# Matmuls and copies reordered in a one-core hybrid kernel, and two tiles' softmax sums and reciprocals moved from VectorE to GpSimd

**Trace summary.** How to read it: one execution, slowest core, us unless ns; L and a number is a source line. 1 busy time by engine, 2 the same in 40 slices (tenths; PEclk the granted TensorE clock), 3 DMA queues, 4 the chain that set the end, 5 groups by cost and what they waited for, 6 DMA issues and landing times.

```text
span 188.1 us, 2961 instructions
## 1 busy us (share of the span) xinstructions
PE 155.7 (83%) x908; PEld 96.2 (51%) x908; DVE 140.7 (75%) x710; ACT 82.3 (44%) x180; POOL 58.0 (31%) x100
## 2 busy tenths in 40 slices
PE   7799999899998999992999679021976899999994
PEld 2259659799686865531234227010542586544432
DVE  0684697996259992699998999999997467753772
ACT  3572576210547978738994057101100441533200
POOL 8694100275016710150532184524532003000000
PEclk9987999999999999998599999955599999999999
DMA  5950000000000000000000000000000000008911
GB/s 169 404 238 0 3 0 0 2 3 0 0 2 3 3 3 0 0 2 0 3 2 0 0 0 2 0 2 0 3 0 0 0 0 2 3 9 203 216 28 56
DMA packets 2419, 6.40 MB, mean 34 GB/s; under 512 B 209, under 2 KB 977, under 8 KB 2146
## 3 DMA queue, kind: packets, MB, share of 16 engines
q1 hardware_dynamic: 2256, 6.03, 10.5%
q10 hardware_dynamic: 146, 0.17, 0.4%
HBM read 5.91 MB, written 0.29 MB: 33 GB/s over the span
## 4 chain that ended last, share of the span: by engine, by line
PE 35%; DVE 34%; ACT 13%; DMA 9%; issue 4%; POOL 3%; SPq 1%; POOLq 0%; DVEq 0%; ACTq 0%
PE ps L1251 30%; ACT arena L1123 7%; DMA arena<-gate_dram 6%; DVE simr L790 3%; PE ps L1351 3%; DVE candr L809 2%; DVE arena L644 2%; DVE conv_sb L794 2%; DVE conv_sb L787 2%; DMA x_sb<-x 2%; DVE arena L812 2%; DVE arena L804 1%; PE ps L1261 1%; DVE xl L484 1%; DVE arena L821 1%
## 5 line engine op out<-in xcount | busy, mean ns | idle before, releaser
L1251 PE MATMUL ps<-idle_work 128*128 128x512 bf16 (+1 forms) x108 | 32.6, 432 | 7.4 <-DVE arena L821 4.4
L1251 PE MATMUL ps<-arena,w_first 128*32 128x256 f32 (+1 forms) x200 | 20.5, 384 | 4.2 <-ACT arena L1123 4.2
L368 POOL TENSOR_TENSOR rstd<-veps,neg_half 128x2 f32<-128x2 f32 x10 | 7.3, 735 | 49.2 <-DVE veps L478 45.6
L1251 PEld LDWEIGHTS ps<-idle_work 128*128 128x128 bf16 x108 | 10.6, 108 | 22.2 <-issue 8.0
L1123 ACT ACTIVATE arena<-qrep,kcol 128x256 f32<-128x256 f32 x52 | 21.0, 494 | 0.2
L374 POOL TENSOR_TENSOR wprod<-wprod 128x256 f32<-128x256 f32 x20 | 14.2, 732 | 18.1 <-DVE wprod L662 18.1
L1251 PEld LDWEIGHTS ps<-arena,w_first 128*32 128x32 f32 (+1 forms) x200 | 13.4, 145 | 9.6 <-ACT arena L1123 5.3
L1251 PE MATMUL ps<-xlT,w_moe 128*128 128x512 f32 x36 | 16.1, 597 | 0.0
L662 DVE TENSOR_TENSOR wprod<-ps,win_w 128x640 f32<-128x640 f32 x20 | 15.6, 816 | 0.4 <-PE ps L1351 0.2
L1251 PE MATMUL ps<-w_first,wprod 128*128 128x128 f32 x100 | 12.8, 277 | 0.0
L395 POOL TENSOR_TENSOR arena<-conv_sb 128x64 f32<-128x64 f32 (+5 forms) x28 | 7.2, 297 | 17.8 <-DVE conv_sb L794 17.8
(11 more groups left out here) (250 smaller groups left out, 318.8 us busy)
## 6 DMA issues: line engine op xcount, KB each, us to landing
arena<-gate_dram SPq DMA_DIRECT2D x4, 512.0 KB, 8.3
w_moe<-pack_moe SPq DMA_DIRECT2D x1, 1728.0 KB, 10.4
w_peer<-pack_peer SPq DMA_DIRECT2D x1, 1057.5 KB, 6.7
w_conv<-pack_conv SPq DMA_DIRECT2D x1, 280.0 KB, 4.0
x_sb<-x SPq DMA_DIRECT2D x1, 256.0 KB, 3.8
out<-x1T SPq DMA_DIRECT2D x2, 128.0 KB, 1.7
w_mid<-pack_mid SPq DMA_DIRECT2D x1, 232.0 KB, 4.0
w_first<-pack_first ACTq DMA_DIRECT2D x1, 167.0 KB, 3.6
```

What stands on the lines that cost most here:

```text
L368: nc.gpsimd.tensor_tensor(rstd[:, tiles], veps[:, tiles], neg_half[:, tiles], ALU.pow).then_inc(s["ln_rstd"], 1)
L1251: return nc.tensor.matmul(out, lhsT, rhs, start=start, stop=stop)
```

**Timings so far.**

| what | before |
|---|---|
| median of 3 runs | 189.74 us (189.72 to 190.2) |
| profiled execution, its own time / span in the trace | 189.81 / 188.1 us |
| busy: TensorE / VectorE / ScalarE / GpSimd | 155.7 / 140.7 / 82.3 / 58.0 us |
| chain that ended last: TensorE / VectorE / ScalarE / GpSimd | 35% / 34% / 13% / 3% |
| GpSimd power of 128x2 (L368), mean of 10 | 735 ns |
| GpSimd idle before it takes up the third tile's pair sums at 118.38 us | 2.76 us |
| ScalarE copies of the third and fourth tiles' similarities (L1164) | 2.04 us for four, from 110.11 us |
| ScalarE offset pieces of the first half (L1045 to L1047), start and end | 22.14 and 23.87 us |

**Task.**

```python
# deformable convolution: depthwise conv, layer norm, gelu, then offsets and mask
x1 = gelu(layernorm(depthwise(x, dw_w) + dw_b))
offset = x1 @ off_w + off_b
mask = softmax((x1 @ mask_w + mask_b).reshape(N, H, W, G, P), -1)
...
# linear attention: numerators and their norm
wv = einsum('bnm,bmc,bn->bcn', Q, KV, 1.0 / einsum('bnm,bm->bn', Q, K.sum(-1) + EPS))
...
# additive attention
h = tanh(q[:, :, None, :] + k[:, None, :, :] + bt)
...
# product-key layer, 8 heads, 64 keys a side
sim = einsum('pbnhd,hkpd->pbnhk', q, keys)
sx, ix = top_k(sim[0], 16)
sy, iy = top_k(sim[1], 16)
all_scores = sx[..., :, None] + sy[..., None, :]
scores, pk_idx = top_k(all_scores.reshape(b, n, 8, 256), 16)
h = softmax(scores, -1) * gelu(einsum('bnd,bnhkd->bnhk', x, down_embed[pk_idx]))
out = einsum('bnhk,bnhkd->bnd', h, up_embed[pk_idx])
```

**Change tried.** The convolution's TensorE order is altered, `numerators` of both linear attentions are placed otherwise, two more query-key sums of the fourth tanh buffer are done on ScalarE, the first two tiles' sums and reciprocals go to GpSimd as halving adds and a power of -1, and ScalarE copies the third tile's similarities two places earlier.

```diff
-        ACT_ADDS = [HB, HB, HB // 2, 0]
+        ACT_ADDS = [HB, HB, HB // 2, HB // 4]
...
+            nc.gpsimd.memset(minus_one[:], -1.0)
...
                 nc.gpsimd.tensor_tensor(pw[:, t % 2], cexp[:, t % 2], pw[:, t % 2], ALU.subtract).then_inc(s["chosen_ready"], 1)
+                if t < TPB:
+                    pool.wait_ge(s["texp_ready"], t + 1)
+                    w = PTOP // 2
+                    while w:
+                        link(nc.gpsimd.tensor_tensor(texp[:, t % 2, :, 0:w], texp[:, t % 2, :, 0:w], texp[:, t % 2, :, w:2 * w], ALU.add))
+                        w //= 2
+                    link(nc.gpsimd.tensor_tensor(crec[:, t % 2], texp[:, t % 2, :, 0], minus_one[:], ALU.pow))
+                else:
+                    pool.wait_ge(s["crec_ready"], t - TPB + 1)
                 pool.wait_ge(s["chosen_ready"], t + 1)
-                pool.wait_ge(s["crec_ready"], t + 1)
                 normalised(pw, pw, t).then_inc(s["pw_ready"], 1)
...
             strike(1)
-            inverse_sum(0)
-            inverse_sum(1)
             lists(2)
...
             normed_copied(2, 1)
+            sim_copy(2)
             exp_unchosen(0)
             exp_chosen(1)
-            sim_copy(2)
             sim_copy(3)
...
-            offset_bias(0)
-            offset_bias(1)
-            stay_busy(4, 7)
+            stay_busy(8, 7)
             conv_transposed(0)
...
             conv_products(2, range(0, K2))
             transposed(0, 0, bank(3))
-            conv_products(3, range(0, 3))
+            conv_products(3, range(0, 1))
+            mask_logits(0)
+            conv_products(3, range(1, K2)).then_inc(s["ln_in"], 1)
+            offset_bias(0)
+            offset_bias(1)
+            offsets(0)
             pe.wait_ge(s["proj_ready"], 2 * WIN)
             offset_bias(2)
-            mask_logits(0)
-            conv_products(3, range(3, K2)).then_inc(s["ln_in"], 1)
-            offsets(0)
             offset_bias(3)
...
-            window_sums(3, range(3, 5))
             numerators(0)
-            window_sums(3, range(5, K2))
+            window_sums(3, range(3, K2))
...
-            numerators(1)
+            numerators(1, range(1))
             transposed(2, 0, bank(T2_BANK[0]))
-            stay_busy(2, 7)
+            numerators(1, range(1, TPB))
```

More of the change, by code:

```diff
@@ L202, in hybrid_kernel @@
         crec = sb("crec", [P, 2, PH_HEADS])
+        minus_one = sb("minus_one", [P, PH_HEADS])
         hgel = sb("hgel", [NC_, NT])
@@ L446, in _ @@
             pool.wait_ge(s["cexp_ready"], t + 1)
-            pool.wait_ge(s["crec_ready"], t + 1)
+            pool.wait_ge(s["crec_ready"], 2)
             normalised(cexp, cexp, t).then_inc(s["norm_last"], 1)
@@ L825, in inverse_sum @@
                 dve.wait_ge(s["texp_ready"], t + 1)
-                if t >= 1:
-                    dve.wait_ge(s["crec_ready"], t)
+                if t == TILES - 1:
+                    dve.wait_ge(s["crec_ready"], 1)
                 link(nc.vector.tensor_reduce(csum[:], texp[:, t % 2], AX.X, ALU.add))
-                if t >= 2:
-                    dve.wait_ge(s["pw_ready"], t - 1)
                 nc.vector.reciprocal(crec[:, t % 2], csum[:]).then_inc(s["crec_ready"], 1)
@@ L1413, in key_sums, with numerators @@
                 last.then_inc(s["kvs_psum"], 1)
-            def numerators(n):
+            def numerators(n, halves=range(TPB)):
                 pe.wait_ge(s["kvs_ready"], n + 1)
@@ L1420, in numerators @@
                     pe.wait_ge(s["q_relu"], 1)
-                for a, t in enumerate(HALVES[n]):
+                for a in halves:
+                    t = HALVES[n][a]
                     mm(num_psum(n)[:, a], qr[:, tokcols(t)], kv_sb[:, n, :], True, False)
                     last = mm(num_psum(n)[:, a], qa[:, tokcols(t)], kv_sb[:, n, :], False, True)
-                last.then_inc(s["num_psum"], 1)
+                if a == TPB - 1:
+                    last.then_inc(s["num_psum"], 1)
             strip = wt("mid", "wx")
```

**Effect.** Run time stayed within half a per cent, down by 0.46%.

| what | before | changed |
|---|---|---|
| median, 20 runs of each | 189.73 us (189.29 to 191.5) | 189.19 us (188.4 to 190.13) |
| ratio to before, 95% interval | | 0.9954 [0.9933, 0.9974] |
| profiled execution, own time / span | 189.81 / 188.1 us | 189.78 / 188.1 us |
| busy TensorE / VectorE / ScalarE / GpSimd | 155.7 / 140.7 / 82.3 / 58.0 us | 160.9 / 139.0 / 82.8 / 63.3 us |

What follows compares the result with a forecast made beforehand. VectorE was taken to bound the product-key stage, where the largest term lies. The terms -1.1 - 0.4 - 0.2 - 0.2 + 0.5 = -1.4 us gave 188.4 us, range 187.5 to 189.4 us.

Steps and rivals of the forecast that it cites:

- Main cause of the gain: Product-key stage, VectorE: third tile's lists start about 109.7 instead of 110.79 us, 1.1 us saved.
- The convolution's order: First half's offsets end about 22.8 instead of 22.0 us, VectorE's tap operation slips to about 24.6; costs 0.5 us.
- the earlier numerators of the first half: Linear attention: numerators of the first half placed earlier, said to give 0.2 us.
- the shorter tanh buffer: Tanh buffer made shorter where TensorE is nearly full, said to give 0.2 us.
- the transposes that pass two numerator products: Third linear-attention transposes go ahead of two numerator products; similarities at 79.14 us start about 0.4 us sooner.
- these four terms: Gains forecast for the third tile's lists (1.1), similarities (0.4), first-half numerators (0.2) and tanh buffer (0.2 us).
- stays hidden: GpSimd's added 5.6 us delays the third tile's pair sums to near 121 us; VectorE needs them only near 124.6.

**Why the prediction was right in direction and too large in size.**

The forecast was 188.4 us, 1.34 us below the 189.74 us of before; measured were 189.19 us, 0.54 us below 189.73 us. The range of 187.5 to 189.4 us held it. The gain came mainly from the two tiles' sums and reciprocals that left VectorE, 1.19 us in the profile. It fell short mainly at the start, where late offsets cost 0.7 us and half clock, in some executions, another 0.60 us, where the forecast counted 0.5 us.

**Main cause of the gain: right.** The forecast said that the third tile's lists would start right after the second tile's strike, 1.1 us sooner, once VectorE no longer makes the two sums and reciprocals and the similarities are copied sooner. In the profile 1.19 us were saved there (110.36 instead of 110.79 us, after similarities that came 0.76 us later). With the sums back on VectorE and the rest of the change kept, the kernel took 190.43 us, ratio to before 1.0009 [0.9979, 1.0039], against 0.9954 [0.9933, 0.9974] for the change: without this move nothing is gained.

**The convolution's order: mis-sized, and the larger loss.** The forecast counted 0.5 us for offsets that now stand behind all products and two biases, and expected VectorE's tap operation to slip from 24.06 to about 24.6 us. It slipped to 24.76 us after a wait of 1.12 us for the offset pieces, and such a delay arrives in full at the second block's similarities. What the forecast left out is the clock: it priced TensorE at full clock. In the three profiles with half clock (1.2 of 2.4 GHz) between 24 and 28 us, the way from the tap operation to the similarities took 55.13 or 55.14 us; in the four with full clock there and the rest of the change kept it took 54.53 or 54.54 us, whether the offsets were late or early, and one of the four is another execution of the changed kernel itself. So in the profile of the change the late offsets are 0.69 us (24.76 against 24.07 us with the old order put back) and the half clock is 0.60 us, 1.29 us together. In the medians the whole was 0.8 us: with the old order put back and the rest kept, the kernel took 188.38 us (0.9935 [0.9915, 0.9954], which overlaps the changed kernel's interval). Late offsets at full clock, made by zero products in the place of the biases, took 189.09 us.

In three of four profiles with the biases late the clock stood at half between 24 and 28 us; in the four with the biases early, the kernel of before among them, it did so in the first 30 us only between 12 and 17 us, where it cost at most 0.1 to 0.2 us (ScalarE's first convolution pieces at 17.57 to 17.67 us, against 17.47 us in the first profile of the change). Why the fall moves is not settled. The kernels with late biases also issue eight zero products at about 11 us where the others issue four, and no run changed these alone.

**The smaller gains: right in kind, a little small.** Between the profile of before and that of the kernel with the old convolution order, which start alike, the earlier numerators of the first half brought 0.13 us (forecast 0.2; VectorE's key sums start at 64.87 instead of 65.00 us), the shorter tanh buffer 0.15 (0.2; the products with the exponentials at 73.02 instead of 73.30), and the transposes that pass two numerator products 0.26 (0.4; the similarities at 78.60 instead of 79.14). These are read from marks; no run took one of the three out alone. Together with the 1.19 us, that kernel's lists start 1.73 us sooner than before, where these four terms were forecast to bring 1.9. Its median fell by 1.43 us (189.81 to 188.38). The difference to 1.73 is not settled: its profile is of its shortest execution (187.80 us).

**GpSimd "stays hidden": missed in a part of the executions.** The forecast estimated 2.8 us a tile for the adds and the power; 1.23 and 1.64 us, 2.9 with the gap between, were measured, so the price was right. What failed was the claim that nothing waits. The forecast ended GpSimd's path at the third tile's pair sums, where VectorE indeed did not wait (they began at 122.15 us, not near 121, and VectorE came to them at 126.14). But the path to VectorE's hidden product of the second tile (its multiplication ahead of the layer's output) leads over TensorE's transposes, and these took 3.65 us at half clock, against 1.95 us in the profile of before. VectorE waited 0.47 us in one profile of the change and 1.46 us in another. The half clock came with the move: with the sums on VectorE, in the kernel before and with them put back, the clock stays full from 97 us until after 120 us, behind both tiles' transposes of 1.95 us each. In the six profiles with the sums on GpSimd it falls between 114 and 120 us, and at least one set of transposes takes 2.9 to 3.7 us. Ahead of the transposes at half clock TensorE had waited 2.4 to 3.4 us for GpSimd. With the power replaced by an add the wait was gone from VectorE, but the ratio stayed at 0.9953 [0.9936, 0.9971]: in the median this is a small part, not the cause of the shortfall.

**The sum.** Of the 0.8 us that are missing, the medians put 0.3 into the convolution's order (0.8 instead of 0.5) and 0.5 into the rest of the change (1.43 instead of 1.9). Each of these differences is about as large as the intervals allow to be seen, and the marks in the profiles are the firmer evidence. The clock of single executions points the same way: the changed kernel's seven executions at a mean granted clock of 0.944 or 0.945 took 188.70 us in the mean, near the forecast of 188.4, and its eight at 0.927 took 189.62 us. That is a correlation. No run held the clock fixed.

**What to carry to other kernels.**

An operation moved ahead pays only if the consumer waits for that operation last: list all the inputs of the consumer, here mask and offsets, and see which one the order delays. With the mask ahead and the biases late the tap operation started 0.69 us later than with the old order, with the mask ahead and the biases early 0.38 us sooner. Work taken off the busiest engine must be followed on its new path to the very next place where the busy engine joins it again, with every hop at its slow price (here transposes at 3.65 instead of 1.95 us), not only to the hop that was first thought of. Where a kernel's executions spread as widely as the gain, one profile is one draw: compare the time between two marks over several kernels' profiles, which here agreed to 0.01 us at either clock, where the totals spread by over 3 us, and give the medians more runs.

**What the runs showed of the hardware.**

A GpSimd power took longer the more elements a partition had: 0.55 us for 128x1, 0.70 to 0.74 for 128x2 and 1.64 for 128x8, while an add of 128x8 took 0.20 us.

TensorE's granted clock stood at half in the first 30 us of every profile, but not at one place: from 12.8 to 16.2 us before, from 24.4 to 27.8 us in one profile of the change, and from 11.5 to 14.9 us, and again at 107 to 110 us, in another of the same kernel. Ahead of the fall at 24.4 us TensorE had been busy without a break (1.00 at 23 to 24 us), last with products of a single row, and then with products of zeros. The Trainium skill, in "TensorE: Matmul & The Clock Gate", section "What's actually happening", says that one kernel had 6, 11 or 14 matmuls at the lower clock at its start, from run to run. The trace here shows a difference between executions of one kernel, too, but of place: the two profiles of the change have their first half clock at 24.4 and at 11.5 us.
